# Key preparation moved behind the residual and the clamp of two feed-forwards

**Profile.** The page is one execution under the profiler, slowest core; times in us unless marked ns, Lnnn a source line. Parts: engine busy times, 40 slices in busy tenths (PEclk is TensorE's granted clock), DMA queues, the critical chain, the costliest instruction groups (busy, mean ns, idle before and its releaser), DMA issues.

```text
span 320.4 us, 7526 instructions; the slowest of 8 cores (318.2 to 320.4 us)
## 1 busy us (share of the span) xinstructions
PE 302.7 (94%) x3028; PEld 245.8 (77%) x3028; DVE 195.2 (61%) x429; ACT 169.9 (53%) x429; POOL 63.2 (20%) x64
## 2 busy tenths in 40 slices
PE   8999999899979999999999899899999999899996
PEld 7576767879867788777787788677778979777676
DVE  3789776363686777778623438977441345887441
ACT  1657777162396676766417223576831322377753
POOL 9356942000300000000008903000000702000000
PEclk9999999999998999999999999999999999999999
DMA  7269940000550000000007870000000683000000
GB/s 160 75 148 313 303 132 2 2 2 0 189 190 0 0 3 0 2 0 1 2 0 259 175 155 10 1 2 3 2 6 2 106 169 73 2 3 3 2 2 6
DMA packets 4566, 20.08 MB, mean 63 GB/s; under 512 B 1877, under 2 KB 2153, under 8 KB 4020
## 3 DMA queue, kind: packets, MB, share of 16 engines
q1 hardware_dynamic: 3392, 18.32, 20.5%
q0 software_dynamic: 832, 1.14, 2.5%
q10 hardware_dynamic: 308, 0.14, 0.3%
HBM read 12.32 MB, written 0.05 MB: 39 GB/s over the span
## 4 chain that ended last, share of the span: by engine, by line
PE 81%; DVE 13%; ACT 3%; issue 2%; DVEq 0%; ACTq 0%
PE PS L679 9%; PE PS L669 8%; PE PS L1292 8%; DVE mx L806 7%; PE PS L263 6%; PE PS L1274 6%; PE PS L644 6%; PE PS L1259 6%; PE PS L1458 2%; PE PS L442 2%; PE PS L284 2%; DVE mx L1368 2%; PE PS L353 2%; PE PS L292 1%; PE PS L272 1%
## 5 line engine op out<-in xcount | busy, mean ns | idle before, releaser
L806 DVE TENSOR_REDUCE mx<-PS 128x1 f32<-128x482 f32 (+2 forms) x114 | 67.5, 644 | 13.4 <-PE PS L644 13.0
L773 ACT ACTIVATE PT<-PS 128x400 f32<-128x400 f32 x144 | 60.4, 515 | 10.2 <-PE PS L669 9.7
L669 PE MATMUL PS<-Qbd,Kcat 128*128 128x400 f32 x144 | 47.1, 376 | 1.6 <-ACT Qbd L763 0.8
L644 PE MATMUL PS<-Kcat,Qbd 128*128 128x482 f32 (+1 forms) x108 | 46.2, 435 | 0.5 <-issue 0.5
L669 PEld LDWEIGHTS PS<-Qbd,Kcat 128*128 128x128 f32 x144 | 24.9, 181 | 13.5 <-ACT PT L773 8.8
L1368 DVE TENSOR_REDUCE mx<-PS 128x1 f32<-128x482 f32 (+3 forms) x39 | 24.9, 654 | 11.8 <-PE PS L1274 11.8
L263 PE MATMUL PS<-const 128*128 128x112 f32 x184 | 29.4, 280 | 1.1 <-ACT sK L1080 0.6
L1329 ACT ACTIVATE P<-PS,shift 128x482 f32<-128x482 f32 (+1 forms) x36 | 23.7, 662 | 11.0 <-DVE shift L1375 10.9
L1335 ACT ACTIVATE Ph<-PS 128x512 fp32r<-128x512 f32 (+4 forms) x39 | 22.5, 580 | 12.5 <-PE PS L1259 12.3
L679 PE MATMUL PS<-PT,Vaug 128*32 128x100 f32 (+1 forms) x1152 | 29.1, 251 | 0.0
L679 PEld LDWEIGHTS PS<-PT,Vaug 128*32 128x32 f32 (+1 forms) x1152 | 24.5, 110 | 5.0 <-issue 2.9
(11 more groups left out here) (280 smaller groups left out, 538.5 us busy)
## 6 DMA issues: line engine op xcount, KB each, us to landing
Kcat<-kh SPq DMA_DIRECT2D x22, 180.5 KB, 3.9
W<-in_w SPq DMA_DIRECT2D x1, 2944.0 KB, 10.7
wc<-in_w1c SPq DMA_DIRECT2D x1, 2688.0 KB, 18.5
ws<-in_w1s SPq DMA_DIRECT2D x1, 2048.0 KB, 10.5
Kcat<-kl SPq DMA_DIRECT2D x11, 180.5 KB, 3.9
W<-in_w SPq DMA_DIRECT2D x1, 1920.0 KB, 9.9
Kleft<-kh POOLq DMA_DIRECT2D x16, 45.1 KB, 4.5
W<-in_w SPq DMA_DIRECT2D x2, 320.0 KB, 7.3
```

Of the source, the lines that this page charges most:

```text
L644: last = pe.matmul(out, Qbd[:, t // 3, q0:q0 + 128], Kcat[:, t // 3, part], start=True, stop=True)
L669: pe.matmul(PS[0:TC[c], 4 + k % 3, 0:GQ], Kcat[:, g, TO[c]:TO[c] + TC[c]], Qbd[:, g, :], start=True, stop=True).then_inc(sem("st"), 1)
L773: act.activation(PT8[0:TC[c], k % RING, :], PS[0:TC[c], 4 + k % 3, 0:GQ], ACT.Exp, scale=S8)\
L806: dve.tensor_reduce(mx8[:, t, k:k + 1], PS[:, i % 3, 0:cols], AX.X, ALU.max)\
```

**Starting point.**

| what | value |
|---|---|
| time, median of 3 (lowest, highest) | 324.71 us (322.93, 327.01) |
| profiled execution: time, span of its slowest core | 322.24 us, 320.4 us |
| TensorE busy, share of the span | 302.7 us, 94% |
| VectorE, ScalarE busy | 61%, 53% |
| granted TensorE clock, 167 to 193 us and 238 to 266 us | 1.00 |
| last product of `lin` (L292) | from 170.07 us, 1.06 us |
| one key projection alone (L431 x2) | 0.80 us |
| products of `h2` (L292) | from 239.96 us, 3.81 us |
| xn of normalisation 5 (L409) | 248.70 us, 0.32 us |
| product over xn for normalisation 6 (L374) | from 249.53 us, 0.38 us |
| first cross-attention scores of layer 2 (L644) | 192.74 us |

**Task.**

```python
# layer 1, the end: gated feed-forward
x = _layer_norm(h, ln3_g, ln3_b) @ w_ff1 + b_ff1
lin, gate = jnp.split(x, 2, axis=2)
h = h + lin * jax.nn.gelu(gate) @ w_ff2 + b_ff2
# layer 2: self-attention, cross-attention over the context, feed-forward of three products
q, k, v = jnp.split(x @ w_qkv + b_qkv, 3, axis=-1)
x = layer_norm(x + (mha(q, k, v) @ w_so + b_so), ln_g, ln_b)
kc = y @ w_k + b_k                       # y is the context
vc = y @ w_v + b_v
x = layer_norm(x + (mha(x @ w_q + b_q, kc, vc) @ w_co + b_co), ln_g, ln_b)
h = jax.nn.relu(x @ w1 + b1)
h = jax.nn.relu(h @ w2 + b2)
x = layer_norm(x + (h @ w3 + b3), ln_g, ln_b)
# layer 3, the start
h = _layernorm(x, ln1_w, ln1_b)
q, k, v = split(h @ qkv_w + qkv_b)       # causal self-attention, then cross-attention: enc @ k_w + k_b, ...
```

**Change tried.** In layer 1's feed-forward one of two key projections ahead of `ff2` goes behind it, and the one that stood behind it goes between the query and the key projections of layer 2's self-attention. VectorE takes the third difference after the residual, and ScalarE makes the residual's bias copy ahead of the third and fourth key copy. In layer 2's feed-forward the third projection goes from behind `h2` to behind the variance of normalisation 5, together with the fourth; the third difference goes behind the clamp of `h2` and normalisation 5, and the last copy and difference go behind normalisation 6. The wait for the third difference is taken out, and with it seven products of `warm` in this stretch (three calls of two, and one of the two ahead of normalisation 5's variance); one more goes to another bank.

```diff
@@ ln_pe, k == 6
                 pe.matmul(tile("c6"), center, lnb[:, :], start=True, stop=False, skip_group_check=True)
-                warm(pe, 4, 2)
                 pe.wait_ge(*xn_ready(5))
@@ self8_pe
                 last.then_inc(sem("s8_" + name), 1)
+                if n == 1 and name == "q":
+                    prep_pe(pe, 1, 3)
...
             if n == 2:
                 pe.wait_ge(*at("cmb_ready", 0, 1))
+                pe.wait_ge(*at("kl_done", n, 4))
@@ self8_dve
             k = n - 1
+            if n == 1:
+                prep_dve(dve, 1, 2)
             dve.wait_ge(*at("s8_q", k, 1))
@@ TensorE
             prep_pe(pe, 1, 1)
-            prep_pe(pe, 1, 2)
             self8_bias(pe, 1)
             pe.wait_ge(*gone("lin"))
             pe.wait_ge(*tile_free("ff2"))
             dense(pe, "ff2", [(w1("c", "ff2", 128 * t, 128 * t + 128), U[:, t, :]) for t in range(4)])
-            prep_pe(pe, 1, 3)
+            prep_pe(pe, 1, 2)
             pe.wait_ge(*x_ready("ff2"))
@@ TensorE
             dense4(pe, "h2", lambda t: [(wcol(1, "w2", 4 * k + t), U[:, k, :]) for k in range(4)])
-            prep_pe(pe, 2, 2)
             self8_bias(pe, 2)
             ln_open(pe, 5)
-            pe.wait_ge(*at("kl_done", 2, 3))
-            warm(pe, 4, 2)
             pe.wait_ge(*gone("h2"))
             ln_terms(pe, 5, U2, 0, 4)
-            ln_pe(pe, 5, lambda j: (prep_pe(pe, 2, 3), warm(pe, 4, 2)) if j else None)
+            ln_pe(pe, 5, lambda j: (prep_pe(pe, 2, 2), prep_pe(pe, 2, 3)) if j else None, 1)
             ln_pe(pe, 6)
...
-            warm(pe, 4, 1)
+            warm(pe, 1, 1)
@@ ScalarE
+            with_bias(act, "b2so", gone("ff2"))
             for j in range(2, 4):
                 prep_act(act, 1, j)
-            with_bias(act, "b2so", gone("ff2"))
@@ ScalarE
-            for j in range(1, 3):
-                prep_act(act, 2, j)
+            prep_act(act, 2, 1)
             ln_act(act, 5)
+            prep_act(act, 2, 2)
+            ln_act(act, 6)
             prep_act(act, 2, 3)
-            ln_act(act, 6)
@@ VectorE
             prep_dve(dve, 1, 1)
-            prep_dve(dve, 1, 2)
             dve.tensor_reduce(keyrow[:, :], sel[:, 0:128:32], AX.X, ALU.add).then_inc(sem("keyrow"), 1)
@@ VectorE
                 if name == "h1":
                     prep_dve(dve, 2, 1)
-                    prep_dve(dve, 2, 2)
             ln_dve(dve, 5, x, "l2g", "l2b")
-            prep_dve(dve, 2, 3)
+            prep_dve(dve, 2, 2)
...
             ln_dve(dve, 6, y, "l3g1", "l3b1")
+            prep_dve(dve, 2, 3)
             self8_dve(dve, 2)
```

**Outcome.** Run time went down by 0.54%.

| | kernel before | changed kernel |
|---|---|---|
| time, median of 20 runs each | 323.44 us | 321.70 us |
| ratio after to before, 95% interval | | 0.9946 (0.9920 to 0.9972) |
| the same, later on one chip (11 and 6 runs) | 324.38 us | 321.42 us, 0.9898 (0.9836 to 0.9960) |
| profiled execution: span of its slowest core | 320.4 us (core 3) | 319.3 us (core 1) |

The change makes the kernel faster by 0.54%, 0.28 to 0.80%, which is 1.75 us of 323.44 and well within 2%. The time itself is the forecast 321.7 us, but from a lower start (323.44 instead of 324.71), and the forecast step was 3.0 us. The times are medians over all runs, but the ratios, and the counts and medians of cores further down, are over fast runs alone, which leaves out executions over 1.5% above the fastest of their kernel.

What follows compares the result with a forecast made beforehand. In both stretches key preparation queued ahead of the feed-forward was taken to end last. 324.71 - 0.95 - 2.05 = 321.7 us, with 319.8 to 323.7 us holding it 8 times in 10.

Steps and rivals of the forecast that it cites:

- the forecast step: Whole kernel: 0.95 us from layer 1's feed-forward and 2.05 us from layer 2's, taking 324.71 to 321.7 us.
- forecast 0.95 us: Layer 1's feed-forward: the residual ends 1.45 us earlier, the fourth projection costs 0.5 us back; net 0.95 us.
- The reading: Layer 1's feed-forward: the residual starts only at 174.60, behind a key difference waiting for a ScalarE copy behind the Gelu table load.
- a projection win 0.5 us ahead of ff2: Layer 1: one projection fewer ahead of ff2 saves some 0.5 us; the fourth, between queries and keys, costs 0.5 us back.
- forecast 2.05 us: Layer 2's feed-forward: 1.6 us until the w3 products plus 0.45 us from the warm-ups taken out; net 2.05 us.
- The first term: Layer 2's feed-forward: with nothing ahead on VectorE, h2's clamp ends near 244.35, and the w3 products move 1.6 us earlier.
- The term that was mis-sized: Layer 2: without two warm-ups at 249.07 (0.62 us), the product over xn, kept until 249.53, comes 0.45 us earlier.
- The step that failed: Layer 2, TensorE: the two projections together fill the time in which projection and warm-ups stood.
- No new wait behind: Cross-attentions at 192.7 and about 269: key rows reach their copies about 1 us later, yet no new wait expected.
- the way in which the kernel could have become slower: Last self-attention: without warm-ups the clock falls to 1.2 GHz, some 4 us of products take twice as long: 325.7 us.

**Why the prediction was right in its mechanism and too large in its sum.**

**The main cause.** The kernel became faster, 321.70 us against 323.44, because VectorE no longer does a key difference ahead of the residual of layer 1's feed-forward and ahead of the clamp of h2 in layer 2's. Two stretches show it on every core: the first runs from the residual that ends layer 1's cross-attention to the first scores of layer 2's self-attention, the second from the clamp of h1 to the last scores of layer 3's self-attention. With VectorE's and ScalarE's order changed alone at the first place, the first stretch went from 12.1 to 11.2 us, all that the whole change gives there. With the clamp put first at the second place, and TensorE's wait for that difference and the two warm-up products behind it out, the second stretch went from 16.6 to 15.35 us, 1.3 of the change's 1.9 us. That wait and the change's seven warm-up products taken out without moving the clamp left the w3 products where they were (6.06 us behind the first product of h2, before 6.11), so the clamp's place is what counts. The other 0.6 us go with the projection moved from behind h2 and with the remaining warm-ups; no run has either of them alone on top of the early clamp.

**Layer 1's feed-forward: forecast 0.95 us, measured 0.9 us.** The reading was that the residual waits behind a difference, which waits for a ScalarE copy behind a table load. That chain was right; only the table was named wrongly. The load ahead of the third key copy is not the Gelu's, which ran at 169.00 us, but that of the exponentials and the logarithm, which ScalarE loads for the layer behind. In the kernel before:

```profile
172.29 1.28 ACT L1566 ACT_TABLE_LOAD   x1
...
173.58 0.47 ACT L450 ACTIVATE kh<-PS 128x361 fp32r<-128x361 f32 x1
```

The residual started 2.03 us behind the start of the ff2 products and now starts 1.07 us behind it. The forecast also had a projection win 0.5 us ahead of ff2 and pay 0.5 us back between queries and keys. That holds as well, with 0.6 us for each: on every core ff2 starts 0.6 us earlier in the stretch, and from the residual's end to the scores it is 4.08 us instead of 3.47. Without any projection moved the stretch was as short, and with only the projections moved it grew from 12.1 to 12.8 us.

The Trainium skill says in "PSUM — Partial Sum Buffer", under "Engine vs sequencer instructions", that the queues of ScalarE and VectorE are strict first in, first out. The trace agrees for VectorE: before the change it sat idle for 1.25 us until 174.09 us, waiting for the difference's copy, although the ff2 products, which the residual behind it needs, were finished at 173.60 us.

**Layer 2's feed-forward: forecast 2.05 us, measured 1.86 us.** The first term, 1.6 us until the w3 products, measured 1.62 (from 6.11 to 4.49 us behind the first product of h2). The term that was mis-sized is the second, 0.45 us for the two warm-up products ahead of the product over xn: it measured 0.24 us. The step that failed is that the two projections together would fill just the time in which one projection and two warm-ups had stood. Two projections keep TensorE for 1.24 us until the next product starts (247.02 to 248.26), a projection and two warm-ups kept it for 1.06 us (247.80 to 248.86 in the kernel before):

```profile
247.80 0.80 PE L431 MATMUL PS<-ctxT,W 97*128 97x361 f32 x2
...
248.86 0.38 PE L371 MATMUL PS<-lnb,const 128*128 128x100 f32 x2
```

With nothing of the key preparation moved and the warm-ups taken out, one projection stands there alone and the product over xn started 0.05 us behind xn; in the changed kernel it starts 0.23 us behind it.

**Warm-ups or moves?** The forecast gave the warm-ups 0.45 us as a term of its own. The two parts are not to be added: the warm-ups taken out alone give 0.4 us, the moves with the warm-ups kept 0.9 us, both together 1.9 us. As long as the clamp is late, the two warm-ups ahead of the w3 products hide in the wait for it: taken out, they move these products by 0.05 us. Put back into the changed kernel, they cost 0.2 us there, and the warm-ups behind them another 0.8 us.

**No new wait behind.** The forecast expected none in the cross-attentions, although the key rows are sent later. Right: 60.9 to 61.0 us between the two stretches, and 64.4 to 64.5 us behind the second, before and after.

**The clock did not fall** where the warm-ups were taken out, which was the way in which the kernel could have become slower: the granted clock is 1.00 over the 14.8 us of the second stretch, on every core.

**From 2.8 us on each core to 1.75 us in the time.** The forecast step was 3.0 us. Here the prediction took the sum of two stretches for the step of the time, which is that of the slowest of eight cores. Over all executions with spans by core, the median core fell from 319.9 to 317.0 us, but the slowest only from 321.1 to 319.3 us (medians of 21 and 23 executions). That the time met the forecast 321.7 us all the same is luck: the step came out 1.25 us too small, and the start 1.27 us lower than the three runs from which the sum began (324.71 us, against 323.44 over 20 runs). At equal clock cores became 2.9 to 3.0 us faster (319.0 to 316.0 us at 1.00). But in the profiled execution of the changed kernel one core stood still for 1.56 us at 42.7 us and ran some 7 us at half the clock, so it set 319.3 us where the next was at 317.7. Both kernels have the same instructions there. Cores with a mean granted clock of 0.9895 or less are 23 of 184 with the changed kernel and 6 of 168 with the one before; they were the slowest core in 13 of 23 executions against 6 of 21. Whether the changed kernel brings them about, or chip and chance do, stays open. On one chip in one round they were 7 of 40 against 5 of 88, and the kernel before alone had 1 of 80 in one round and 5 of 88 in another. In the two traces of the changed kernel the clock falls nowhere in a part that was changed. A standstill of this kind, 1.4 to 1.6 us long and ahead of both stretches, is on 2 of 16 cores in the two traces of the changed kernel and on none of 8 in the kernel before, but also on 2 of 8 in the kernel before with only the projections of layer 1's feed-forward moved. A second measurement gave 0.9898 with an interval (0.9836 to 0.9960) that holds both the 1.75 and the 2.8 us.

**What to carry to other kernels.**

Filler work (here key preparation for the next layer) belongs in an engine's list behind the instruction that the next layer waits for, not ahead of it; ask of each filler what it waits for itself, since it blocks for the sum of its wait and its work. Such a filler can be waited for on more than one engine: here the clamp stood behind it on VectorE while TensorE waited for the same difference and then ran warm-ups, and taking out the warm-ups with that wait alone gave 0.4 us, the moves alone 0.9 us, both 1.9 us. Where the time is that of the slowest of several cores, compare stretches core by core, and do not take the typical core's step for that of the time: here it was 2.8 us against 1.75.

**What the runs showed of the hardware that was not expected.**

The granted clock fell not where the warm-ups were taken out but behind waits of TensorE, and not each time. With only the projections of layer 1's feed-forward moved, TensorE waits 1.42 us for the residual on all eight cores. Stretches of core 2 and then of core 7 of that run (start and end, length, busy time with instructions of TensorE's products, its weight loads, VectorE, ScalarE and GpSimd, then granted clock, DMA share, GB/s):

```profile
170.00:175.00 5.00, 5.00 (x39) 4.31 (x37) 2.15 (x5) 3.95 (x6) 3.95 (x5) 1.00 0.86 338
175.00:177.50 2.50, 1.08 (x9) 0.89 (x9) 0.83 (x3) 0.60 (x2) 2.50 (x1) 1.00 0.03 12
177.50:180.00 2.50, 1.97 (x15) 1.53 (x13) 1.40 (x3) 1.33 (x3) 2.39 (x1) 1.00 0.00 0
```

```profile
170.00:175.00 5.00, 3.58 (x23) 2.67 (x22) 1.94 (x6) 2.23 (x3) 4.88 (x3) 0.99 0.31 117
175.00:177.50 2.50, 2.50 (x11) 2.18 (x10) 0.95 (x2) 0.74 (x2) 2.19 (x2) 0.50 0.01 2
177.50:180.00 2.50, 2.14 (x19) 1.63 (x21) 0.29 (x1) 0.59 (x1) 2.50 (x6) 0.50 1.04 183
180.00:185.00 5.00, 5.00 (x47) 4.82 (x40) 2.25 (x3) 0.00 (x0) 3.57 (x8) 0.50 0.82 151
```

Behind the same wait core 2 stayed at full clock, as did six others, and core 7 ran at half of it for some 10 us. That cost core 7 1.7 us up to the scores of layer 2's self-attention (14.5 against 12.8 us) and 2.4 us from there to layer 2's feed-forward (63.3 against 60.9). TensorE's products wait 0.73 us at this place in the kernel before, and in the changed kernel not at all.

One such wait stands in both kernels, far from the change, and much of the spread between cores comes with it. At about 94 us TensorE waits 2.0 us for ScalarE on all eight cores of the kernel before. Behind it the clock fell to half on five of them, which took 71.4 to 71.7 us from there to the start of the first stretch; on the other three it did not fall, and they took 70.3 us. The five are those with a mean clock of 0.995 and spans of 319.8 to 320.4 us, the three those with 1.000 and 318.2 to 319.1 us. A single long wait is not the only way down: with the moves made and the warm-ups kept, one core fell to half at about 202 us behind two waits of 0.6 and 0.4 us, and lost 1.1 us.

The Trainium skill says in "TensorE: Matmul & The Clock Gate", under "What's actually happening", that TensorE's array has two states, at 1.2 and at 2.4 GHz. The granted 0.50 and 1.00 of these stretches agree, and the 0.99 is a mean over a stretch in which it fell.

The table load ahead of the exponentials took 1.28 us, and the next copy on ScalarE started 0.01 us behind it (172.29 + 1.28 = 173.57, copy at 173.58). The Trainium skill gives in "ScalarE: Activation LUTs", under "What ACT_TABLE_LOAD costs", about 1283 ns for the load and a drain of about 1380 ns with it; the first figure agrees, the second does not show between the neighbours of this load, and the measurement decides.
